# Layer 0 attention in a two-layer transformer kernel: query tiles in reversed order, with reversed storage

## The diff under test

Storage position i now holds token tile 7 - i. The host reverses the tiles of `x`, of the positional table and of the rotary tables. Query position i attends positions i to 7, the diagonal tile first, so the first 16 units have 1024 keys and the last 16 have 128. Everything per tile (side work, experts, layer 1) keeps its order by position. The stores into the scratch and the output go to the mirrored tile; the load of the mixed rows is eight DMAs of one tile in place of two of four.

```diff
--- before.py
+++ after.py
@@ -289,7 +289,7 @@
 
         def chunks(i):
 
-            return [(c, min(4, i + 1 - c)) for c in range(0, i + 1, 4)]
+            return [(c, min(4, NT - i - c)) for c in range(0, NT - i, 4)]
 
         chunk_end = []
         for u in range(NU):
@@ -400,18 +400,17 @@
 
             for t in range(NT):
                 sp.wait_ge(av_ready, 2 * (t + 1))
-                sp.dma_start(scratch[:, t * P:(t + 1) * P, :].rearrange("h p n -> p h n"),
+                sp.dma_start(scratch[:, (NT - 1 - t) * P:(NT - t) * P, :].rearrange("h p n -> p h n"),
                              av[:, t % 2, :].rearrange("p (h n) -> p h n", h=H1)).then_inc(shuffled[t], 16)
             for t in range(NT):
                 sp.wait_ge(shuffled[t], 16)
             rows = scratch.rearrange("h s n -> (h s n)").rearrange("(t p n) -> p t n", p=P, n=E)
-            for j in range(2):
-                sp.dma_start(mixed_rows[:, 4 * j:4 * j + 4, :], rows[:, 4 * j:4 * j + 4, :]) \
-                    .then_inc(loaded["mixed"][j], 16)
+            for t in range(NT):
+                sp.dma_start(mixed_rows[:, t, :], rows[:, NT - 1 - t, :]).then_inc(loaded["mixed"][t // 4], 16)
             ov = out.rearrange("(t p) n -> p t n", p=P)
             for t in range(NT):
                 sp.wait_ge(x_out, t + 1)
-                sp.dma_start(ov[:, t, :], x[:, t, :]).then_inc(stored, 16)
+                sp.dma_start(ov[:, NT - 1 - t, :], x[:, t, :]).then_inc(stored, 16)
             sp.wait_ge(stored, 16 * NT)
 
 
@@ -438,7 +437,7 @@
 
             for u in range(NU):
                 i, h = unit(u)
-                w = (i + 1) * P
+                w = (NT - i) * P
                 pool.wait_ge(rinv_ready, u + 1)
                 g.tensor_tensor(probs[:, u % 4, 0:w], probs[:, u % 4, 0:w],
                                 rinv[:, u % 4:u % 4 + 1].to_broadcast([P, w]), ALU.mult).then_inc(normed, 1)
@@ -1333,15 +1332,16 @@
                         pe.wait_ge(tmp_used, NKV)
                     if u >= 2:
                         pe.wait_ge(exp_done, u - 1)
-                    w = (i + 1) * P
+                    w = (NT - i) * P
                     for c in range(0, w, 512):
                         cw_ = min(512, w - c)
                         bank = psS[:, 2 * (u % 2) + c // 512, :]
-                        diag = c + cw_ == w
-                        ins = mm(bank[:, 0:cw_], qT[:, i, h, :], kT[:, h // QPG, c:c + cw_], True, not diag)
+                        diag = c == 0
+                        ks = slice(i * P + c, i * P + c + cw_)
+                        ins = mm(bank[:, 0:cw_], qT[:, i, h, :], kT[:, h // QPG, ks], True, not diag)
                         if diag:
 
-                            ins = mm(bank[:, cw_ - P:cw_], ident_b[:, :], mask_b[:, :], False, True)
+                            ins = mm(bank[:, 0:P], ident_b[:, :], mask_b[:, :], False, True)
                     ins.then_inc(scores, 1)
                 if LAG <= st_ < NU + LAG:
                     u = st_ - LAG
@@ -1364,11 +1364,11 @@
                         if G >= 1:
                             pe.wait_ge(oT_lo, G)
                     vs = slice(g_ * P, (g_ + 1) * P)
-                    products = [(j, *vp) for j in range(i + 1) for vp in ((0, 0), (0, 1), (1, 0))]
+                    products = [(j, *vp) for j in range(NT - i) for vp in ((0, 0), (0, 1), (1, 0))]
                     n_ = len(products)
                     for m in range(part * n_ // QPG, (part + 1) * n_ // QPG):
                         j, wv, wp = products[m]
-                        ins = mm(psO[:, :], v_hl[:, wv, j, vs],
+                        ins = mm(psO[:, :], v_hl[:, wv, i + j, vs],
                                  pT[:, G % 2, wp, j, :, :].rearrange("p h n -> p (h n)"), m == 0, m == n_ - 1)
                     if part == QPG - 1:
                         ins.then_inc(pv, 1)
@@ -1511,7 +1511,7 @@
             def projection_step(t):
                 if t < NP:
                     if t % 2 == 0:
-                        pe.wait_ge(loaded["mixed"][t // 2], 16)
+                        pe.wait_ge(loaded["mixed"][t // 2], 64)
                     if t >= 2:
                         pe.wait_ge(a_lo, t - 1)
                     for k in range(2 * KE):
@@ -1624,16 +1624,16 @@
     pe[:, 0::2], pe[:, 1::2] = np.sin(ang), np.cos(ang)
     inv1 = (f32(1.0) / f32(10000.0) ** (np.arange(0, 16, 2, dtype=f32) / f32(16))).astype(f32)
     fr = (pos * inv1).astype(f32)
-    cos = np.repeat(np.cos(fr), 2, axis=1).reshape(8, 128, 16).transpose(1, 0, 2)
-    sin = np.stack([-np.sin(fr), np.sin(fr)], -1).reshape(8, 128, 16).transpose(1, 0, 2)
+    cos = np.repeat(np.cos(fr), 2, axis=1).reshape(8, 128, 16)[::-1].transpose(1, 0, 2)
+    sin = np.stack([-np.sin(fr), np.sin(fr)], -1).reshape(8, 128, 16)[::-1].transpose(1, 0, 2)
     bkv = a["L0_attn_bkv"].reshape(4, 2, 128)
     d = {
-        "x": a["L0_attn_x"].reshape(S, E),
+        "x": a["L0_attn_x"].reshape(8, 128, E)[::-1].reshape(S, E),
         "cs": np.concatenate([a["L0_c"].reshape(2, 128), a["L1_c"].reshape(2, 128)]).T,
         "wmod0": a["L0_wmod"], "wmod1": a["L1_wmod"],
         "wq": a["L0_attn_wq"], "bq": a["L0_attn_bq"].reshape(16, 128).T,
         "wkv": a["L0_attn_wkv"], "bk": bkv[:, 0].T, "bv": bkv[:, 1].reshape(1, 512),
-        "wo": a["L0_attn_wo"], "peT": pe.T, "ident": np.eye(128, dtype=f32),
+        "wo": a["L0_attn_wo"], "peT": pe.reshape(8, 128, D)[::-1].reshape(S, D).T, "ident": np.eye(128, dtype=f32),
         "mask": np.triu(np.full((128, 128), -1e30, f32), 1), "iota": np.arange(128, dtype=f32)[None],
         "wr": a["L0_ffn_w_router"], "wg": a["L0_ffn_w_gate"], "wu": a["L0_ffn_w_up"], "wd": a["L0_ffn_w_down"],
         "swg": a["L0_ffn_shared_w_gate"], "swu": a["L0_ffn_shared_w_up"], "swd": a["L0_ffn_shared_w_down"],
```

## The computation

```python
h = _layernorm(x, axis=-1) * (1 + ca) + sa
x = x + ga * _L0_attn_ref(h, ...)     # 16 query heads, 4 key/value groups, D = 128, causal
h = _layernorm(x, axis=-1) * (1 + cb) + sb
x = x + gb * _L0_ffn_ref(h, ...)      # router, top 4 of 128, 8 basis experts, a shared one
...
x = x + ga * _L1_attn_ref(h, ...)     # per token, over its 16 heads of 16
x = x + gb * _L1_ffn_ref(h, ...)      # top 2 of 8 experts, a shared one
```

```python
q = q + pe
k = k + pe
scores = jnp.einsum('bgqtd,bgksd->bgqts', q, k) / math.sqrt(D)
causal = jnp.tril(jnp.ones((t, t), dtype=bool))
scores = jnp.where(causal, scores, -jnp.inf)
probs = jax.nn.softmax(scores, axis=-1)
out = jnp.einsum('bgqts,bgksd->btgqd', probs, v).reshape(b, t, G * QPG * D)
return out @ wo
```

## Baseline

| | |
|---|---|
| time, median of 3 | 877.9 us (877.12 to 880.11) |
| span of the profiled execution | 875.9 us |
| PE busy | 746.7 us (85%) |
| DVE busy | 644.9 us (74%) |
| ACT busy | 329.4 us (38%) |
| POOL busy | 270.8 us (31%) |
| chain that ended last, by engine | PE 58%, DVE 27%, issue 8%, ACT 5%, DMA 1% |
| negmax reductions (one a unit) | first start 116.8, last 470.0 us |

### Its profile

How to read it: one execution, slowest core, us unless ns; L and a number is a source line. 1 busy time by engine, 2 the same in 40 slices (tenths; PEclk the granted TensorE clock), 3 DMA queues, 4 the chain that set the end, 5 groups by cost and what they waited for, 6 DMA issues and landing times.

```text
span 875.9 us, 11714 instructions
## 1 busy us (share of the span) xinstructions
PE 746.7 (85%) x4128; PEld 510.9 (58%) x4168; DVE 644.9 (74%) x1338; ACT 329.4 (38%) x787; POOL 270.8 (31%) x209
## 2 busy tenths in 40 slices
PE   4999987789899999999999987958776876567997
PEld 2444455555466666665655775846555666455776
DVE  4565566767776868768778465989999996548886
ACT  3320045655565646556665132411000000145342
POOL 0000023334344444444443122525444453043000
PEclk8999989999999999999999998978888879669999
DMA  8200000002000000000002300000000101100000
GB/s 330 96 1 28 23 7 1 2 1 97 24 20 1 1 1 1 1 1 1 1 0 75 117 1 1 1 1 1 0 7 7 12 7 19 48 1 1 13 13 25
DMA packets 29945, 21.64 MB, mean 25 GB/s; under 512 B 18448, under 2 KB 26944, under 8 KB 29632
## 3 DMA queue, kind: packets, MB, share of 16 engines
q1 hardware_dynamic: 29888, 20.89, 7.6%
HBM read 18.79 MB, written 2.10 MB: 24 GB/s over the span
## 4 chain that ended last, share of the span: by engine, by line
PE 58%; DVE 27%; issue 8%; ACT 5%; DMA 1%; POOL 0%; SPq 0%; ACTq 0%; DVEq 0%; POOLq 0%
PE psS L1248 30%; PE psO L1248 11%; PE psM L1248 7%; PE psT L1354 6%; DVE q_region L1013 3%; DVE q_region L1057 2%; DVE negmax L911 2%; DVE q_region L1022 2%; PE psT L1248 2%; DVE pt_region L921 1%; DVE wkv_region L904 1%; DVE pt_region L1046 1%; ACT wq_region L601 1%; PE psT L1594 1%; DVE wq_region L1046 1%
## 5 line engine op out<-in xcount | busy, mean ns | idle before, releaser
L443 POOL TENSOR_TENSOR wq_region<-wq_region,rinv 128x128 f32<-128x128 f32 (+7 forms) x128 | 146.7, 1146 | 282.7 <-DVE rinv L899 282.7
L1248 PE MATMUL psS<-k_region,q_region 128*128 128x512 f32 (+5 forms) x704 | 199.2, 409 | 16.1 <-DVE q_region L1212 9.0
L1248 PEld LDWEIGHTS psS<-k_region,q_region 128*128 128x128 f32 (+1 forms) x704 | 99.4, 152 | 72.1 <-issue 50.1
L911 DVE TENSOR_REDUCE negmax<-psS 128x1 f32<-128x128 f32 (+7 forms) x128 | 95.8, 749 | 46.5 <-PE psS L1248 45.8
L590 ACT ACTIVATE pt_region<-psT 128x512 bf16<-128x512 f32 (+3 forms) x192 | 87.2, 489 | 110.2 <-PE psT L1354 109.5
L1248 PE MATMUL psO<-pt_region,v_region 128*128 128x512 bf16 x398 | 106.4, 381 | 21.7 <-DVE wkv_region L904 18.6
L601 ACT ACTIVATE wq_region<-psS,negmax 128x128 f32<-128x128 f32 (+7 forms) x128 | 94.8, 741 | 57.2 <-DVE negmax L911 56.1
L921 DVE TENSOR_TENSOR pt_region<-psT,pt_region 128x512 bf16<-128x512 f32 (+3 forms) x192 | 100.4, 551 | 16.9 <-ACT pt_region L590 16.2
L1248 PE MATMUL psT<-q_region,ident 128*128 128x256 f32 x256 | 75.7, 467 | 30.6 <-DVE q_region L1022 28.9
L1354 PE MATMUL psT<-ident,wq_region 128*128 128x128 f32 x576 | 86.2, 277 | 0.7 <-DVE pt_region L921 0.6
L1248 PEld LDWEIGHTS psT<-q_region,ident 128*128 128x128 f32 x256 | 61.1, 242 | 43.7 <-DVE q_region L1022 32.1
(11 more groups left out here) (204 smaller groups left out, 1085.2 us busy)
## 6 DMA issues: line engine op xcount, KB each, us to landing
wq_region<-in_wq SPq DMA_DIRECT2D x1, 2048.0 KB, 12.6
pt_region<-in_wo SPq DMA_DIRECT2D x4, 512.0 KB, 10.3
k_region<-in_w SPq DMA_DIRECT2D x2, 792.0 KB, 4.9
pt_region<-in_wmod SPq DMA_DIRECT2D x1, 1536.0 KB, 15.8
x<-in_x SPq DMA_DIRECT2D x2, 512.0 KB, 5.8
wkv_region<-in_wkv SPq DMA_DIRECT2D x1, 1024.0 KB, 8.5
pt_region<-in_wmod SPq DMA_DIRECT2D x1, 1024.0 KB, 13.1
q_region<-in_wg SPq DMA_DIRECT2D x1, 1024.0 KB, 4.9
```

Source lines behind the costliest of these rows:

```text
L443: g.tensor_tensor(probs[:, u % 4, 0:w], probs[:, u % 4, 0:w], rinv[:, u % 4:u % 4 + 1].to_broadcast([P, w]), ALU.mult).then_inc(normed, 1)
L911: v.tensor_reduce(negmax[:, u % 4:u % 4 + 1], psS[:, 2 * (u % 2):2 * (u % 2) + 2, :] .rearrange("p a n -> p (a n)")[:, 0:w], AX.X, ALU.max ...
L1248: return te.matmul(out_, lhsT=lhsT, rhs=rhs, start=start, stop=stop)
```

## On the chip

Change in run time: +1.5%.

The kernel with the change takes 891.0 us (890.17 to 892.92, 4 runs) against 877.98 us before: a ratio of 1.0151, 95% interval 1.0129 to 1.0173. It is slower by 13 us.

The account below looks back on a forecast made before the run. TensorE was taken as the limit where many key tiles are attended, waiting on other engines where few are. Terms +12, +1, +3, +1 and -2 sum to +15, so 892.9, stated as 892 us, 8 in 10 between 877 and 904.

Parts of the forecast that it names:

- the largest term: Stage of one key tile: 34 us in place of 16, less about 6 of TensorE work leaving the end, so +12.
- The smaller terms: Two-tile stage +1, pipeline fill by the first large units +3, eight small loads +1, clock at the start -2 us.
- TensorE hides the others in large stages and waits in small ones: Attention stages: TensorE busy 67.4 of 68 us with eight key tiles, 11.7 of 16 with one, waiting for other engines.
- The stage of one key tile takes 34 us in place of 16: Last attention stage: splits and side work bring VectorE to 26 us; scaled by the three-tile stage, 34 us, not 16.
- 6 us of TensorE work leave the end: End of the attention stretch: about 6 of the 18 us are TensorE work that leaves it, so +12 remains.
- The stage of two key tiles loses 1 us more by idling: Two-tile stage: it gets a whole tile's side work and not half, +1 us.
- Filling the pipeline by large units costs 3 us: Start of the attention: the first units of eight key tiles fill the pipeline more slowly, +3 us.
- Eight small loads in place of two before the last projection, 1 us: Before the last projection: eight small loads replace two, +1 us.
- The slow clock at the start comes back, -2: First attention stage: TensorE is full there, so the low clock's loss is regained, -2 us.
- The rival: Last stages: two-tile TensorE work and projections fill gaps, splits hide in the drain; 872 us; faster by over 0.3%: 0.19.
- Its other half: First stage, in the 872 us case: its 4.3 idle us and slow clock vanish.

## Afterwards

### Why the prediction was right

The main cause of the 13 us: the splits of the expert weights and the side work of a tile (residual, norm, router), which the stage of eight key tiles had hidden under its TensorE work, now stand in the stage of one key tile, where little hides them. That stage grew from 17.0 to 32.6 us. With the splits left out it took 24.2 and the kernel 883.2 us in place of 891.0; with the side work left out as well it took 21.0 and the kernel 878.1. In the kernel before the same splits, left out, gave 2.7 us, of which 0.8 before the first expert, against 9.4 before the first expert in the changed one.

What that shows is this. With the splits left out of both kernels the changed one is slower by 8.0 us (883.2 against 875.2) and no longer by 13.0, so the place of the splits is worth 5.1, a difference of times with intervals of 1.5 to 2 us each. The side work takes another 5.1 of the 8.0 with it, but it was not left out of the kernel before, and part of this is work that would save time anywhere. So the splits' part is shown by runs of both kernels, and the side work's is an upper bound. The last 2.8 us are not traced to anything; before the first expert only 0.5 of them is seen (490.4 against 489.85 us).

The forecast was 892 us and slower; 891.0 was measured. The direction, the place and the size of the largest term held. The smaller terms mostly did not, with errors to both sides, so it is luck that the sum came within 1 us.

- **TensorE hides the others in large stages and waits in small ones.** Right. The stage of seven key tiles was busy 64.19 of 64.20 us, that of one 20.41 of 32.60.
- **The stage of one key tile takes 34 us in place of 16, for 26 us of VectorE work scaled by how a three-tile stage had run.** Nearly right: 32.6 in place of 17.0. The three-tile stage was read from a window that began 2.8 us before it; cut at its first reduction it took 35.5 us for 26.0 of VectorE. VectorE was busy 21.9 us in the stage of one key tile, as part of the router work falls behind its last reduction, and idle for 10.7 where the scaling had 8. 7.7 of the 10.7 stood ahead of splits of which ScalarE's half was not made. The longest of these waits, 2.77 us, was for more than the split: ScalarE had the norm outputs of the tile to make first.
- **6 us of TensorE work leave the end.** Right in kind, too small: the stretch behind the last reduction fell by 8.4 us, and the stages of seven to two took up 17.3 us, as those of eight and the end gave 19.5. Little is won by that; it is for the most part the same work elsewhere.
- **The stage of two key tiles loses 1 us more by idling.** Missed: it idles 6.4 us as before.
- **Filling the pipeline by large units costs 3 us.** Too large: the first stage idled 1.3 us where the stage of eight had idled 0.6 or less, and started 0.7 later; 1.4 to 2.
- **Eight small loads in place of two before the last projection, 1 us.** Missed: behind the last expert of layer 0 both kernels take the same time to the end, 304.9 and 305.1 us.
- **The slow clock at the start comes back, -2.** This step failed. The start did run at full clock. But the clock fell instead where TensorE now waits: 0.84 in the stage of one key tile and 0.72 behind it. Counted as length times the missing share, the slow clock went from 5.3 us to 11.8. So the forecast had put the whole loss down to waits, where about 8 us of idle time were measured in all stretches and the rest of the 13.4 us was TensorE being busy for longer with the same work, about 5.6 (both are estimates, as some matmul records are missing from the trace of the kernel before). A gap of 4.12 us was followed by a stretch at 0.67 with transposes of 0.42 us in place of 0.28. With the splits left out the stage ran at 1.00, with only the side work left out at 0.78, so there the slow clock comes with the splits and their waits. How much it adds by itself stays open: two idle matmuls of 512 columns for each unit of the stage raised the clock to 0.95 and 1.00 there and the kernel stayed at 891.6 us, but their own time on TensorE, about 7 us by an estimate, is as much as the slow clock's share fell there (from 8.6 to 1.7 us).

The rival was that the products of the two-tile stage and the projections fill the gaps of the last stages, for 872 us. It did not come about: they did move into the last stages, and TensorE still waited there for VectorE and ScalarE, 12.2 us in the stage of one key tile where it had been 4.6. Its other half was right: the first stage idled 1.3 us and ran at full clock.

The descending order has a cost of its own too. With seven key tiles first, one next to last and eight last, splits and side work had the large stage back, and the kernel still took 885.9 us. The stage of one key tile idled 8.0 us: a whole tile's side work met it, and the same gap of 3.00 us stood ahead of that tile's transposes as in the changed kernel without splits. The stage of eight idled 4.8 us, most of it at its start, where it followed the smallest stage and had no large products behind to cover its first units.

### What to carry to other kernels

Where units of unequal size are pipelined and a fixed extra piece follows each, one stage late, ask which size each extra piece meets: running the small ones first, when no extra work exists yet, and the large ones last, over the extra work and the preparation of the next phase, is what hid it here. Reversing an order moves hidden work to the place with the least cover, so keep one-time work (splits, conversions) under large units, as far as its buffers allow: 5 of the 13 us came back when a large stage stood over it again. Look at busy time as well as idle time per stage, since behind its waits TensorE can take longer for the same work, here 0.42 us for a transpose of 0.28. And compare the counts of matmul records before comparing idle times of two traces: 31 missing records hid about 2.5 us of the rise here.

### What was not expected of the hardware

The inverse root of the variance on GpSimd (a power of 128x1) took 0.55 us in the median of 16, and 1.46 us or a little more in three of them, at 481.2, 569.2 and 577.9 us:

```profile
L435 POOL TENSOR_TENSOR rstd<-ve,mhalf x16: 550/551/1469, 213.6 to 602.6; 128x1 f32<-128x1 f32 x16
```

Each of the three ran while VectorE made a split of 128x1024 from two SBUF inputs, 1.22 us long. The Trainium skill, "GPSIMD Engine Reference", section "Specifications", says that GpSimd shares its SBUF interfaces with VectorE and contends with its instructions of two SBUF inputs; the trace agrees, and so do the runs with the splits left out. There the instruction that had met the split took 0.55 us, in the changed kernel (at 474.6 us) and in the kernel before (at 448.6 us, where it had taken 1.46). In the latter VectorE had its reduction of 1.21 us from PSUM beside it instead. In the stage of one key tile VectorE did not stand idle for the longer instruction: it had other work until the result was there.

Holding the clock up with idle products changed nothing in the time: the clock of the last two stretches went from 0.84 and 0.72 to 0.95 and 1.00 while their length went from 44.8 to 44.7 us.
